# An LSTM layer behind a conditioned low-rank layer: recurrent products split by pairs of gates, bias of the projections moved to ScalarE

## Chip, cores and metric
One core of one Trainium2 chip. The metric is the device time of one execution in microseconds; the kernel before has a median of 2570.22 us in 3 runs (2569.73 to 2575.84).

## What is computed
Two layers in a row over x of shape (8, 512, 512), that is 8 sequences of 512 steps with 512 features. The first, short part makes low-rank weights from the condition and adds a two-matrix layer with a Gelu between. The second is an LSTM:

```python
xW = jnp.einsum('ntd,dg->ntg', x, Wx) + b
def step(carry, xw_t):
    prev_h, prev_c = carry
    a = xw_t + prev_h @ Wh
    i = jax.nn.sigmoid(a[:, :Hdim])
    f = jax.nn.sigmoid(a[:, Hdim:2 * Hdim])
    o = jax.nn.sigmoid(a[:, 2 * Hdim:3 * Hdim])
    g = jnp.tanh(a[:, 3 * Hdim:])
    next_c = f * prev_c + i * g
    next_h = o * jnp.tanh(next_c)
    return ((next_h, next_c), next_h)
```

`h0` is the condition, `c0` is zero, and the output is the layer's input plus all h. So 512 steps follow one another, and each needs h of the step before times Wh (512 x 2048).

## The kernel before
It has a setup of some 170 us (weights, condition, Wh cut into three bf16 parts, the first tile's work) and then one loop over the 512 steps, written out in full. 16 steps are a tile (`BT`).

The 512 hidden units are cut into two halves (`nh` 0 and 1) and four chunks `c` of 128 on the contraction side; chunks 0 and 1 are h of half 0, chunks 2 and 3 are h of half 1. h stands as three bf16 parts side by side in 32 columns, which are the stationary operand; the moving operand is one of three parts of Wh, 256 columns (four gates by 64 units) at a time. Four such matmuls fill the array's four column tiles (`tile_position`), and what is called a round below is these four. `products(c, nh)` is three rounds into the bank `ps_rec[nh]`. A step has eight of them, 96 matmuls, all on L535: with h of half 0 (L541) chunk 0 for both halves and chunk 1 for half 0; then, when h of half 1 is there (L545), chunks 2 and 3 for half 0, which finishes it, and chunks 2, 3 and 1 for half 1.

VectorE transposes a finished bank in blocks of 32 into `xw` (`turn_half`, L723), beside the projected inputs, and reduces both to the gate inputs (`gate_inputs`, L728). ScalarE makes the gates with one Tanh (L378). VectorE makes the gate products (L735) and the cell state (L740), ScalarE its tanh (L381), VectorE h and the rests for its bf16 parts (L745, L750, L754). Each instruction waits for the one before it by a semaphore, and the order of the two halves on VectorE is written out in `step`.

Into the gaps of the loop the next tile's first layer and projections are put as 96 small products in 16 slots, one slot a step (`prep`, all by L474 in column tiles, float32): u, mid, v, x1 and then eight pieces wx0 to wx7 of x @ Wx. ScalarE takes mid (Gelu, L340); VectorE takes the others: u and v with a mask (L706), x1 (L709), and each wx piece with its bias into the other `xw` (L717). `prep_taken` counts what was taken, and TensorE waits for it before it writes a bank again. Mid is in `ps_y`, u and v in `ps_ada[0]`, x1 in `ps_turn`, the wx pieces in turn in `ps_prep[0]` and `ps_prep[1]`. At a tile's end VectorE also transposes the next x (`turn_x`, L689) ahead of the step's first transpose and, one step later, the finished output (L696). In the last tile, which has nothing to prepare, TensorE runs four products of the identity on the whole array a step (`keep_warm`, L522).

Of the kernel before, what the change touches and what calls it, by code (L numbers as in the profile page):

```python
# [28 lines left out]
P = 128  # L29
F32 = mybir.dt.float32  # L30
BF16 = mybir.dt.bfloat16
ALU = mybir.AluOpType
# [5 lines left out]
PARTS = 3  # L38
GROUP = 32
NG = P // GROUP  # L40
WARM = 4
LN_EPS = 1e-5

# [24 lines left out]
def cond_residual_lstm(nc, x, cond, base_up, base_down, ln_gamma, ln_beta, w1, bias1, w2, bias2,  # L68
# [15 lines left out]
    with ExitStack() as ctx:  # L84
# [78 lines left out]
        ps_y = psum("ps_y")  # L163
        ps_ada = [psum("ps_ada0"), psum("ps_ada1")]
        ps_turn = psum("ps_turn")
        ps_mid = ps_y
        rank_x1_banks = ps_ada[0], ps_turn
        first_banks = ps_rec


        cond_loaded, small_loaded, consts_loaded = sem("cond_loaded"), sem("small_loaded"), sem("consts_loaded")
# [143 lines left out]
        @block.scalar  # L315
        def _(act):
            SIG = (GATES - 1) * D
            act.dma_start(ident[:], ident_in).then_inc(consts_loaded, 16)
            act.dma_start(pick[:], pick_in).then_inc(consts_loaded, 16)
            act.dma_start(mask[:], mask_in).then_inc(consts_loaded, 16)  # L320
            act.dma_start(bias2_sb[:], bias2.rearrange("(q c p r) -> p q c r", q=4, c=KC, r=R)).then_inc(consts_loaded, 16)
            act.wait_ge(ln_var, 1)
            nc.scalar.activation(stat[:, 3:4], stat[:, 2:3], ACT.Sqrt).then_inc(ln_root, 1)
            act.wait_ge(vecs_ready, 1)
            act.wait_ge(hid_mm, 1)
            act.wait_ge(cleared, 4)
            for l in range(KC):
                nc.scalar.activation(hid_t[:, l, 0:B], ps_prep[0][:, l * B:l * B + B], ACT.Gelu,
                                     bias=bias1_t[:, l:l + 1]).then_inc(hid_ready, 1)

            act.dma_start(up_raw, base_up.rearrange("(k p) l -> p k l", p=P)).then_inc(up_loaded, 16)
            for k in range(2):
                load_chunk(act, stages[k], wh, k, wh_loaded[k])
            for j in range(NG):
                act.dma_start(down_sb[GROUP * j:GROUP * j + GROUP],
                              base_down[P * j:P * j + P].rearrange("(k u) l -> u k l", u=GROUP)).then_inc(down_loaded, 16)

            def gelu_slot(m16):
                act.wait_ge(prep_mm, m16 + MID_SLOT + 1)
                nc.scalar.activation(mid_t.rearrange("p c t -> p (c t)"), ps_mid[:], ACT.Gelu).then_inc(prep_taken, 1)  # L340


            for k in range(KC):
                if k == KC - 1:
                    gelu_slot(0)
                st = stages[k % 2]
                act.wait_ge(wh_loaded[k % 2], 16 * NG * (k // 2 + 1))
                nc.scalar.mul(st[:, 0:SIG], st[:, 0:SIG], 0.5).then_inc(wh_halved, 1)
                act.wait_ge(wh_halved, k + 1)
                nc.scalar.copy(wh_parts[:, 0, k], st).then_inc(wh_part1, 1)  # L350
                act.wait_ge(wh_rest1, k + 1)
                nc.scalar.copy(wh_parts[:, 1, k], st).then_inc(wh_part2, 1)
                if k >= 1:
                    act.wait_ge(wh_split, k)
                    nxt = k + 1
                    if nxt < KC:
                        load_chunk(act, stages[nxt % 2], wh, nxt, wh_loaded[nxt % 2])
                    else:
                        load_chunk(act, stages[0], wx, 0, wx_loaded[0])
            act.wait_ge(wh_split, KC)  # L360
            load_chunk(act, stages[1], wx, 1, wx_loaded[1])

            act.wait_ge(up_turned, KC)
            for k in range(KC):
                st = stages[k % 2]
                act.wait_ge(wx_loaded[k % 2], 16 * NG * (k // 2 + 1))
                for g in range(GATES):
                    cols = slice(g * D, g * D + D)
                    nc.scalar.mul(by_fold(wx_sb[:, k, cols]), folded(st[:, cols]),
                                  2.0 if g == GATES - 1 else 1.0).then_inc(wx_folded, 1)  # L370
                if k + 2 < KC:
                    act.wait_ge(wx_folded, GATES * (k + 1))
                    load_chunk(act, st, wx, k + 2, wx_loaded[k % 2])

            def step(t, s, prepare):
                for nh in pair:
                    act.wait_ge(inputs_done[nh], t + 1)
                    nc.scalar.activation(gates[nh][:, 0:GATES * HG], inputs[nh], ACT.Tanh,  # L378
                                         scale=0.5).then_inc(gates_done[nh], 1)
                    act.wait_ge(c_done[nh], t + 1)  # L380
                    nc.scalar.activation(tanh_c[nh], gates[nh][:, GATES * HG:], ACT.Tanh,  # L381
                                         scale=0.5).then_inc(tanh_c_done[nh], 1)
                if prepare and s == MID_SLOT:
                    gelu_slot(t - s + BT)

            for t in range(T):
                step(t, t % BT, t < T - BT)


        @block.tensor  # L390
        def _(pe):
# [97 lines left out]
                return by_columns(dst, rank_weights[:, cols], rank_rhs, start=False,  # L489
                             stop=(l == KC - 1 or not together))  # L490

            def prep(m16, k, par, banks=rank_x1_banks):

                ps_rank, ps_x1 = banks
                for unit, i in SLOT[k]:
                    if unit == "u":
                        if i == 0:
                            pe.wait_ge(x_turned, m16 + 16)
                        last = by_columns(ps_rank[:, 0:TOK], rank_columns(2, i), x_t[:, i], start=(i == 0), stop=(i == KC - 1))
                    elif unit == "mid":  # L500
                        last = low_rank_matmul(i, ps_mid, down_sb, x_t, b2_t, u_m, m16 + TAKEN["u"])
                    elif unit == "v":
                        if i == 0:
# [15 lines left out]
            def keep_warm():  # L519

                for _ in range(WARM):
                    nc_mm(ps_mid[:, 0:P], ident[:], ident[:], start=True, stop=True)  # L522

            def recur(t):

# [1 line left out]

                def products(c, nh, first=False, final=False):  # L530
                    for w in range(PARTS):
                        rhs = wh_parts[:, w, c].rearrange("p (g c) -> p g c", g=GATES)
                        for j in range(NG):
                            u0 = P * j + HU * nh
                            last = nc_mm(ps_rec[nh][GROUP * j:GROUP * j + GROUP, 0:GATES * HU],  # L535
                                         h_bits[:, c, :, 1], rhs[:, :, u0:u0 + HU],
                                         start=(first and w == 0), stop=(final and w == PARTS - 1),
                                         tile_position=(0, GROUP * j))
                    return last

                pe.wait_ge(h_ready[0], t + 1)  # L541
                products(0, 1, first=True)
                products(0, 0, first=True)
                products(1, 0)
                pe.wait_ge(h_ready[1], t + 1)  # L545
                products(2, 0)
                products(3, 0, final=True).then_inc(rec_mm[0], 1)
                products(2, 1)
                products(3, 1)
                products(1, 1, final=True).then_inc(rec_mm[1], 1)  # L550

            def step(t, s, par, prepare):
                recur(t)
# [21 lines left out]
            for k in range(MID_SLOT + 1):  # L575
                prep(0, k, 0, first_banks)
            pe.wait_ge(prep_taken, TAKEN["mid"])
            x1_args = first_banks[1], up_t, mid_t, a1_t, v_m, TAKEN["v"], True
            for l in range(KC):
                for c in range(KC):  # L580
                    low_rank_matmul(l * (KC + 1) + c, *x1_args)
# [19 lines left out]
        def _(dve):  # L601
# [96 lines left out]
            def prep(m16, k, par, banks=rank_x1_banks):  # L698

                ps_rank, ps_x1 = banks  # L700
                for unit in FINISHED[k]:
                    if unit == "mid":
                        continue
                    dve.wait_ge(prep_mm, m16 + k + 1)
                    if unit in ("u", "v"):
# [1 line left out]
                    elif unit == "x1":  # L707
                        dve.wait_ge(x_turned, m16 + 16)
                        last = stt(x1_t[par].rearrange("p c t -> p (c t)"), x_t.rearrange("p c t -> p (c t)"), 2.0,  # L709
                                   ps_x1[:], ALU.mult, ALU.add)  # L710
                    else:
                        piece = int(unit[2:])
                        nh, g = divmod(piece, GATES)
                        dst = xw[par][:, nh, g * HC:g * HC + HC, :, LEAD:].rearrange("p c b t -> p c t b")
                        src = ps_prep[piece % 2][:, 0:HC * TOK].rearrange("p (c t b) -> p c t b", c=HC, b=B)
                        bias = gate_bias[:, nh, g].unsqueeze(2).unsqueeze(3).broadcast_to([P, HC, BT, B])
                        last = tt(dst, src, bias, ALU.add)  # L717
                    last.then_inc(prep_taken, BT + 1 - len(UNITS) if unit == UNITS[-1][0] else 1)


            def turn_half(t, s, par, nh):
                dve.wait_ge(rec_mm[nh], t + 1)
                nc.vector.transpose(xw[par][:, nh, :, :, s:s + LEAD], ps_rec[nh][:, 0:GATES * HU]).then_inc(turn_done[nh], 1)  # L723

            def gate_inputs(t, s, par, nh):

                dve.wait_ge(turn_done[nh], t + 1)
# [28 lines left out]
            def step(t, s, par, prepare, output):  # L756
                if s == 0 and prepare:
                    turn_x(t + BT)
                turn_half(t, s, par, 0)
                gate_inputs(t, s, par, 0)  # L760
                turn_half(t, s, par, 1)
                products(t, 0)
                cell(t, 0)
                gate_inputs(t, s, par, 1)
# [77 lines left out]
```

## Time and profile before

| | before |
|---|---|
| median of 3 runs | 2570.22 us |
| the profiled execution | 2566.32 us |
| its span | 2564.4 us |
| TensorE matmuls busy | 2349.3 us, 92% |
| weight loads busy | 2065.8 us, 81% |
| VectorE busy | 1912.5 us, 75% |
| ScalarE busy | 533.7 us, 21% |
| L535 matmuls | 49152 |
| L723 transposes | 1024 of 456 ns |
| L717 bias additions | 256 of 606 ns |

A busy share is an average over the whole span and counts time in which pipelined matmuls only drain. The groups by line tell the cost of one instruction and what ended the idle time before it. The timeline of a step tells what waited for what.

### The profile page before, as it was taken

What the parts mean: (1) busy time and instruction counts of PE and PEld (TensorE: products, weight loads), DVE (VectorE), ACT (ScalarE), POOL (GpSimd) and SP (SyncE); (2) the same over time, 40 slices, a digit from 0 to 9 for tenths busy, and PEclk for the clock granted to TensorE, in tenths of its full rate; (3) what the DMA queues carried; (4) which work ended last, traced back from release to release, by engine and by line L of the source; (5) the groups of instructions that cost most, each with busy time, mean ns of one, the idle gap of its engine ahead of it and who ended that gap; (6) DMA issues with size and microseconds to landing.
All of it is one profiled execution on the core that took longest, in us unless ns stands there. A gap on an engine that the chain in (4) does not pass through costs nothing. (4 is left out here: it accounts for less than half of the span.)

```text
span 2564.4 us, 168746 instructions
## 1 busy us (share of the span) xinstructions
PE 2349.3 (92%) x78569; PEld 2065.8 (81%) x78569; DVE 1912.5 (75%) x8168; ACT 533.7 (21%) x2115; POOL 33.2 (1%) x12
## 2 busy tenths in 40 slices
PE   5689999999999999999999999999999999999997
PEld 2368888888888888888888888888888888888886
DVE  2138777777877777787777777777777777777776
ACT  2212222222122222222222222222222122222221
POOL 2200000000000000000000000000000000000000
PEclk8889999999999999999999999999999999999999
DMA  9920000000000000000000000000000000000000
GB/s 309 323 91 5 13 13 13 13 13 13 6 12 13 13 13 13 13 6 11 13 13 13 13 13 7 10 13 13 12 13 13 8 9 13 13 12 13 8 8 7
DMA packets 55832, 72.91 MB, mean 28 GB/s; under 512 B 11396, under 2 KB 44368, under 8 KB 54104
## 3 DMA queue, kind: packets, MB, share of 16 engines
q1 hardware_dynamic: 50056, 51.44, 6.6%
q8 instruction: 614, 10.06, 1.7%
q10 hardware_dynamic: 5072, 10.67, 1.7%
q14 instruction: 90, 0.74, 0.1%
HBM read 53.69 MB, written 8.39 MB: 24 GB/s over the span
## 5 line engine op out<-in xcount | busy, mean ns | idle before, releaser
L535 PE MATMUL ps_rec<-wh_parts,h_sb 128*32 128x256 bf16 x49152 | 1463.8, 274 | 143.8 <-DVE h_sb L754 138.7
L535 PEld LDWEIGHTS ps_rec<-wh_parts,h_sb 128*32 128x32 bf16 x49152 | 1224.1, 97 | 375.5 <-DVE h_sb L754 318.4
L723 DVE STREAM_TRANSPOSE xw<-ps_rec 128x256 f32<-128x256 f32 x1024 | 466.9, 456 | 268.7 <-PE ps_rec L535 235.1
L378 ACT ACTIVATE gates<-w_sb 128x64 f32<-128x64 f32 x1024 | 263.3, 257 | 1403.6 <-DVE w_sb L728 1345.2
L474 PE MATMUL ps_prep<-pool_region,wx_sb 128*32 128x128 f32 x16384 | 498.0, 273 | 1.2 <-DVE pool_region L709 0.9
L474 PEld LDWEIGHTS ps_prep<-pool_region,wx_sb 128*32 128x32 f32 x16384 | 450.7, 110 | 3.6 <-issue 1.6
L728 DVE TENSOR_REDUCE w_sb<-xw 128x64 f32<-128x256 f32 x1024 | 426.5, 416 | 17.6
L381 ACT ACTIVATE w_sb<-gates 128x16 f32<-128x16 f32 x1024 | 221.6, 216 | 515.4 <-DVE gates L740 515.4
L745 DVE SCALAR_TENSOR_TENSOR h_sb<-gates,w_sb 128x16 f32<-128x16 f32 x1024 | 196.9, 192 | 144.4 <-ACT w_sb L381 144.4
L750 DVE TENSOR_TENSOR h_sb<-h_sb 128x16 f32<-128x16 f32 x1024 | 196.8, 192 | 34.9
L754 DVE TENSOR_TENSOR h_sb<-h_sb 128x16 f32<-128x16 f32 x1024 | 189.7, 185 | 17.5
L740 DVE SCALAR_TENSOR_TENSOR gates<-w_sb 128x16 f32<-128x16 f32 x1024 | 179.1, 175 | 17.6
L735 DVE SCALAR_TENSOR_TENSOR w_sb<-gates 128x32 f32<-128x32 f32 x1024 | 175.8, 172 | 0.0
L717 DVE TENSOR_TENSOR xw<-ps_prep,vecs_t 128x256 f32<-128x256 f32 x256 | 155.2, 606 | 11.1 <-PE ps_prep L474 11.1
L474 PE MATMUL ps_y<-pool_region,down_sb 128*32 128x128 f32 x4096 | 145.0, 273 | 0.0
L474 PE MATMUL ps_turn<-pool_region,up_t 128*32 128x128 f32 x3968 | 135.4, 273 | 0.0
L474 PEld LDWEIGHTS ps_y<-pool_region,down_sb 128*32 128x32 f32 x4096 | 114.1, 110 | 2.5 <-issue 2.4
L474 PEld LDWEIGHTS ps_turn<-pool_region,up_t 128*32 128x32 f32 x3968 | 110.2, 110 | 0.1
L773 DVE SCALAR_TENSOR_TENSOR w_sb<-h_sb,pool_region 128x32 f32<-128x32 f32 x512 | 105.0, 205 | 0.0
L428 PE MATMUL ps_ada<-w_sb,hid_t 128*32 128x256 f32 x512 | 61.7, 640 | 42.6 <-DMA w_sb<-in_L_cond_W_dram 40.5
L669 DVE COPY ada_row<-ps_ada 128x256 f32<-128x256 f32 x16 | 6.8, 424 | 118.0 <-PE ps_ada L428 118.0
L428 PEld LDWEIGHTS ps_ada<-w_sb,hid_t 128*32 128x32 f32 x512 | 19.1, 134 | 74.9 <-DMA w_sb<-in_L_cond_W_dram 43.2
(94 smaller groups left out, 554.4 us busy)
## 6 DMA issues: line engine op xcount, KB each, us to landing
w_sb<-in_L_cond_W_dram SPq DMA_DIRECT2D x16, 2048.0 KB, 26.2
x_sb<-in_x_dram SPq DMA_DIRECT2D x512, 16.0 KB
out_dram<-w_sb SPq DMA_DIRECT2D x512, 16.0 KB
xw<-in_L_cond_Wh_dram ACTq DMA_DIRECT2D x16, 256.0 KB, 12.4
xw<-in_L_cond_Wx_dram ACTq DMA_DIRECT2D x16, 256.0 KB, 9.3
pool_region<-in_L_cond_W_dram SPq DMA_DIRECT2D x1, 1024.0 KB, 6.4
wx_sb<-in_L_cond_base_up_dram ACTq DMA_DIRECT2D x1, 1024.0 KB, 13.9
down_sb<-in_L_cond_base_down_dram ACTq DMA_DIRECT2D x4, 256.0 KB, 25.1
```

Of the source, the lines that this page charges most:

```text
L378: nc.scalar.activation(gates[nh][:, 0:GATES * HG], inputs[nh], ACT.Tanh, scale=0.5).then_inc(gates_done[nh], 1)
L381: nc.scalar.activation(tanh_c[nh], gates[nh][:, GATES * HG:], ACT.Tanh, scale=0.5).then_inc(tanh_c_done[nh], 1)
L474: last = nc_mm(dst[cols], weights[:, cols], rhs, start=start, stop=stop, tile_position=(0, GROUP * g))
L535: last = nc_mm(ps_rec[nh][GROUP * j:GROUP * j + GROUP, 0:GATES * HU], h_bits[:, c, :, 1], rhs[:, :, u0:u0 + HU], start=(first and w == 0), ...
L717: last = tt(dst, src, bias, ALU.add)
L723: nc.vector.transpose(xw[par][:, nh, :, :, s:s + LEAD], ps_rec[nh][:, 0:GATES * HU]).then_inc(turn_done[nh], 1)
L728: nc.vector.tensor_reduce(inputs[nh].rearrange("p (k b) -> p k b", b=B), xw[par][:, nh, :, :, s + 1:s + 1 + LEAD], AX.X, ALU.add).then_inc ...
L735: stt(prods[nh], g[:, 0:2 * HG], 1.0, g[:, 3 * HG:5 * HG], ALU.add, ALU.mult).then_inc(prods_done[nh], 1)
L740: stt(gates[nh][:, 4 * HG:], prods[nh][:, HG:], 0.5, prods[nh][:, 0:HG], ALU.mult, ALU.add).then_inc(c_done[nh], 1)
L745: stt(h2[nh], by_chunk(gates[nh][:, 2 * HG:3 * HG]), 1.0, by_chunk(tanh_c[nh]), ALU.add, ALU.mult).then_inc(h_full[nh], 1)
L750: tt(rest1[nh], h2[nh], h2_hi[nh], ALU.subtract).then_inc(h_rest[nh], 1)
L754: tt(rest2[nh], rest1[nh], rest1_hi[nh], ALU.subtract).then_inc(h_ready[nh], 1)
```

## The change
The recurrent products go by pairs of gates. Each half has two banks, one for gates i and f and one for o and g (`rec_banks`); a product has 128 moving columns in place of 256, so a step has 192 matmuls. VectorE transposes each bank by itself, four transposes of 128x128 a step. The order on TensorE stays by what h is ready, but with the pairs inside: after the wait for h of half 1, chunks 2 and 3 of half 0 for the first pair and then for the second, and then chunks 1, 2 and 3 of half 1 for the first and the second pair.

The bias of the wx pieces is added by ScalarE, with an Identity activation for each 128 columns, two a piece, at the end of each step behind its last tanh. The banks of u, mid, v and x1 move to `ps_turn`, `ps_prep[0]` and `ps_prep[1]` (mid and x1 share theirs with wx pieces), with one more wait of TensorE ahead of mid.

```diff
+PAIR = GATES // 2
...
+        rec_banks = (ps_rec[0], ps_y), (ps_rec[1], ps_ada[1])
+
+        first_banks = ps_rec[0], ps_y, ps_rec[1]
+        later_banks = ps_turn, ps_prep[0], ps_prep[1]
...
+            def projection(m16, k, par):
+
+                for unit in FINISHED[k]:
+                    if unit.startswith("wx"):
+                        piece = int(unit[2:])
+                        nh, g = divmod(piece, GATES)
+                        act.wait_ge(prep_mm, m16 + k + 1)
+                        for c in range(HC):
+                            dst = xw[par][:, nh, g * HC + c, :, LEAD:].rearrange("p b t -> p t b")
+                            src = ps_prep[piece % 2][:, c * TOK:c * TOK + TOK].rearrange("p (t b) -> p t b", b=B)
+                            last = nc.scalar.activation(dst, src, ACT.Identity, bias=gate_bias[:, nh, g, c:c + 1])
+                        last.then_inc(prep_taken, BT + 1 - len(UNITS) if unit == UNITS[-1][0] else 1)
...
+                if prepare:
+                    projection(t - s + BT, s, 1 - par)
...
                     elif unit == "mid":
+                        if i == 0 and m16:
+                            pe.wait_ge(prep_taken, m16)
...
-                            last = nc_mm(ps_rec[nh][GROUP * j:GROUP * j + GROUP, 0:GATES * HU],
-                                         h_bits[:, c, :, 1], rhs[:, :, u0:u0 + HU],
+                            last = nc_mm(rec_banks[nh][i][GROUP * j:GROUP * j + GROUP, 0:PAIR * HU],
+                                         h_bits[:, c, :, 1], rhs[:, PAIR * i:PAIR * i + PAIR, u0:u0 + HU],
...
                 pe.wait_ge(h_ready[0], t + 1)
-                products(0, 1, first=True)
-                products(0, 0, first=True)
-                products(1, 0)
+                for i in pair:
+                    products(0, 1, i, first=True)
+                    products(0, 0, i, first=True)
+                    products(1, 0, i)
                 pe.wait_ge(h_ready[1], t + 1)
-                products(2, 0)
-                products(3, 0, final=True).then_inc(rec_mm[0], 1)
-                products(2, 1)
-                products(3, 1)
-                products(1, 1, final=True).then_inc(rec_mm[1], 1)
+
+                for i in pair:
+                    products(2, 0, i)
+                    products(3, 0, i, final=True).then_inc(rec_mm[0], 1)
+                for i in pair:
+                    products(1, 1, i)
+                    products(2, 1, i)
+                    products(3, 1, i, final=True).then_inc(rec_mm[1], 1)
...
-                        bias = gate_bias[:, nh, g].unsqueeze(2).unsqueeze(3).broadcast_to([P, HC, BT, B])
-                        last = tt(dst, src, bias, ALU.add)
...
-            def turn_half(t, s, par, nh):
-                dve.wait_ge(rec_mm[nh], t + 1)
-                nc.vector.transpose(xw[par][:, nh, :, :, s:s + LEAD], ps_rec[nh][:, 0:GATES * HU]).then_inc(turn_done[nh], 1)
+            def turn_gates(t, s, par, nh, i):
+                dve.wait_ge(rec_mm[nh], 2 * t + 1 + i)
+                lo = PAIR * HC * i
+                nc.vector.transpose(xw[par][:, nh, lo:lo + PAIR * HC, :, s:s + LEAD],
+                                    rec_banks[nh][i][:, 0:PAIR * HU]).then_inc(turn_done[nh], 1)
...
-                turn_half(t, s, par, 0)
+                turn_gates(t, s, par, 0, 0)
+                turn_gates(t, s, par, 0, 1)
                 gate_inputs(t, s, par, 0)
-                turn_half(t, s, par, 1)
+                turn_gates(t, s, par, 1, 0)
+                turn_gates(t, s, par, 1, 1)
```

## Rows read from the trace of the kernel before

**Rows 1.** The page's first part, and the granted clock in 40 slices

```profile
PE 2349.3 (92%) x78569; PEld 2065.8 (81%) x78569; DVE 1912.5 (75%) x8168; ACT 533.7 (21%) x2115; POOL 33.2 (1%) x12
...
PEclk8889999999999999999999999999999999999999
```

**Rows 2.** Groups by line: operation, shapes, count | busy us, mean ns | idle before, releaser

```profile
L535 PE MATMUL ps_rec<-wh_parts,h_sb 128*32 128x256 bf16 x49152 | 1463.8, 274 | 143.8 <-DVE h_sb L754 138.7
L535 PEld LDWEIGHTS ps_rec<-wh_parts,h_sb 128*32 128x32 bf16 x49152 | 1224.1, 97 | 375.5 <-DVE h_sb L754 318.4
L723 DVE STREAM_TRANSPOSE xw<-ps_rec 128x256 f32<-128x256 f32 x1024 | 466.9, 456 | 268.7 <-PE ps_rec L535 235.1
...
L717 DVE TENSOR_TENSOR xw<-ps_prep,vecs_t 128x256 f32<-128x256 f32 x256 | 155.2, 606 | 11.1 <-PE ps_prep L474 11.1
...
L696 DVE STREAM_TRANSPOSE w_sb<-w_sb 128x512 f32<-128x512 f32 x32 | 22.5, 702 | 0.1
```

**Rows 3.** The instructions of L723: ns min/median/max, first and last start

```profile
L723 DVE STREAM_TRANSPOSE xw<-ps_rec x1024: 406/455/474, 172.1 to 2553.8; 128x256 f32<-128x256 f32 x171
```

**Rows 4.** Timeline of a step amid a tile: start, length us, instruction [idle before]

```profile
1041.33 0.22 ACT L381 ACTIVATE w_sb<-gates 128x16 f32<-128x16 f32 x1 [0.47 <-DVE gates L740]
...
1042.28 1.54 PEld L535 LDWEIGHTS ps_rec<-wh_parts,h_sb 128*32 128x32 bf16 x60 [0.15 <-DVE h_sb L754]
1043.17 0.46 DVE L723 STREAM_TRANSPOSE xw<-ps_rec 128x256 f32<-128x256 f32 x1 [0.30 <-PE ps_rec L535]
1043.66 0.42 DVE L728 TENSOR_REDUCE w_sb<-xw 128x64 f32<-128x256 f32 x1
...
1044.12 0.26 ACT L378 ACTIVATE gates<-w_sb 128x64 f32<-128x64 f32 x1 [2.57 <-DVE w_sb L728]
1044.15 0.46 DVE L723 STREAM_TRANSPOSE xw<-ps_rec 128x256 f32<-128x256 f32 x1
1044.53 0.15 DVE L735 SCALAR_TENSOR_TENSOR w_sb<-gates 128x32 f32<-128x32 f32 x1
...
1045.88 2.86 PE L535 MATMUL ps_rec<-wh_parts,h_sb 128*32 128x256 bf16 x96 [0.25 <-DVE h_sb L754]
...
1046.91 1.54 PEld L535 LDWEIGHTS ps_rec<-wh_parts,h_sb 128*32 128x32 bf16 x60 [0.15 <-DVE h_sb L754]
```

**Rows 5.** Timeline early in the first tile, first transposes of two steps without L717

```profile
176.76 0.47 DVE L723 STREAM_TRANSPOSE xw<-ps_rec 128x256 f32<-128x256 f32 x1 [0.64 <-PE ps_rec L535]
...
181.39 0.45 DVE L723 STREAM_TRANSPOSE xw<-ps_rec 128x256 f32<-128x256 f32 x1 [0.83 <-PE ps_rec L535]
```

**Rows 6.** Timeline at a tile's end, from one second-half load to the next

```profile
916.38 0.60 DVE L717 TENSOR_TENSOR xw<-ps_prep,vecs_t 128x256 f32<-128x256 f32 x1
916.39 1.54 PEld L535 LDWEIGHTS ps_rec<-wh_parts,h_sb 128*32 128x32 bf16 x60 [0.15 <-DVE h_sb L754]
917.07 0.71 DVE L689 STREAM_TRANSPOSE pool_region<-x_sb 128x512 f32<-128x512 f32 x1
...
921.33 1.54 PEld L535 LDWEIGHTS ps_rec<-wh_parts,h_sb 128*32 128x32 bf16 x60 [0.16 <-DVE h_sb L754]
```

**Rows 7.** Timelines: eight float32 matmuls in column tiles, and eight on the whole array

```profile
1002.16 0.39 PE L474 MATMUL ps_y<-pool_region,down_sb 128*32 128x128 f32 x8
...
2497.98 1.16 PE L522 MATMUL ps_y<-ident 128*128 128x128 f32 x8
```

**Rows 8.** Timeline of 1036.595 to 1036.630 us, the start of a step's products

```profile
1036.60 0.12 PEld L535 LDWEIGHTS ps_rec<-wh_parts,h_sb 128*32 128x32 bf16 x8 [0.52 <-DVE h_sb L754]
1036.61 0.29 PE L535 MATMUL ps_rec<-wh_parts,h_sb 128*32 128x256 bf16 x4 [0.25 <-DVE h_sb L754]
```

**Rows 9.** Groups of ScalarE by line and shape

```profile
L378 ACT ACTIVATE gates<-w_sb 128x64 f32<-128x64 f32 x1024 | 263.3, 257 | 1403.6 <-DVE w_sb L728 1345.2
L381 ACT ACTIVATE w_sb<-gates 128x16 f32<-128x16 f32 x1024 | 221.6, 216 | 515.4 <-DVE gates L740 515.4
...
L328 ACT ACTIVATE hid_t<-ps_prep,vecs_t 128x8 f32<-128x8 f32 x4 | 0.7, 268 | 0.0
```

More of the change, by code:

```diff
@@ L165, in cond_residual_lstm @@
         ps_turn = psum("ps_turn")
-        ps_mid = ps_y
-        rank_x1_banks = ps_ada[0], ps_turn
-        first_banks = ps_rec
+        rec_banks = (ps_rec[0], ps_y), (ps_rec[1], ps_ada[1])
+        first_banks = ps_rec[0], ps_y, ps_rec[1]
+        later_banks = ps_turn, ps_prep[0], ps_prep[1]
         cond_loaded, small_loaded, consts_loaded = sem("cond_loaded"), sem("small_loaded"), sem("consts_loaded")
@@ L336, in _, with gelu_slot @@
                               base_down[P * j:P * j + P].rearrange("(k u) l -> u k l", u=GROUP)).then_inc(down_loaded, 16)
-            def gelu_slot(m16):
+            def gelu_slot(m16, ps_mid):
                 act.wait_ge(prep_mm, m16 + MID_SLOT + 1)
@@ L344, in _ @@
                 if k == KC - 1:
-                    gelu_slot(0)
+                    gelu_slot(0, first_banks[1])
                 st = stages[k % 2]
@@ L373, in _, with step @@
                     load_chunk(act, st, wx, k + 2, wx_loaded[k % 2])
-            def step(t, s, prepare):
+            def projection(m16, k, par):
[9 more added lines that the diff above has]
+                        last.then_inc(prep_taken, BT + 1 - len(UNITS) if unit == UNITS[-1][0] else 1)
+            def step(t, s, par, prepare):
                 for nh in pair:
@@ L383, in step @@
                 if prepare and s == MID_SLOT:
-                    gelu_slot(t - s + BT)
+                    gelu_slot(t - s + BT, later_banks[1])
+                if prepare:
+                    projection(t - s + BT, s, 1 - par)
+            act.wait_ge(bias_doubled, 1)
+            for k in range(X1_SLOT + 1, BT):
+                projection(0, k, 0)
             for t in range(T):
-                step(t, t % BT, t < T - BT)
+                step(t, t % BT, t // BT % 2, t < T - BT)
         @block.tensor
@@ L490, in low_rank_matmul, with prep @@
                              stop=(l == KC - 1 or not together))
-            def prep(m16, k, par, banks=rank_x1_banks):
-                ps_rank, ps_x1 = banks
+            def prep(m16, k, par, banks=later_banks):
+                ps_rank, ps_mid, ps_x1 = banks
                 for unit, i in SLOT[k]:
@@ L521, in keep_warm, with products @@
                 for _ in range(WARM):
-                    nc_mm(ps_mid[:, 0:P], ident[:], ident[:], start=True, stop=True)
+                    nc_mm(later_banks[1][:, 0:P], ident[:], ident[:], start=True, stop=True)
             def recur(t):
-                def products(c, nh, first=False, final=False):
+                def products(c, nh, i, first=False, final=False):
                     for w in range(PARTS):
@@ L577, in _ @@
             pe.wait_ge(prep_taken, TAKEN["mid"])
-            x1_args = first_banks[1], up_t, mid_t, a1_t, v_m, TAKEN["v"], True
+            x1_args = first_banks[2], up_t, mid_t, a1_t, v_m, TAKEN["v"], True
             for l in range(KC):
@@ L696, in turn_y, with prep @@
                 nc.vector.transpose(blocks_of_32(y_sb), y_t[par]).then_inc(y_turned, 16)
-            def prep(m16, k, par, banks=rank_x1_banks):
-                ps_rank, ps_x1 = banks
+            def prep(m16, k, par, banks=later_banks):
+                ps_rank, ps_mid, ps_x1 = banks
                 for unit in FINISHED[k]:
-                    if unit == "mid":
+                    if unit == "mid" or unit.startswith("wx"):
                         continue
@@ L710, in prep @@
                                    ps_x1[:], ALU.mult, ALU.add)
[L711 to L715, printed above, removed]
-                        bias = gate_bias[:, nh, g].unsqueeze(2).unsqueeze(3).broadcast_to([P, HC, BT, B])
-                        last = tt(dst, src, bias, ALU.add)
-                    last.then_inc(prep_taken, BT + 1 - len(UNITS) if unit == UNITS[-1][0] else 1)
-            def turn_half(t, s, par, nh):
-                dve.wait_ge(rec_mm[nh], t + 1)
-                nc.vector.transpose(xw[par][:, nh, :, :, s:s + LEAD], ps_rec[nh][:, 0:GATES * HU]).then_inc(turn_done[nh], 1)
+                    last.then_inc(prep_taken, 1)
+            def turn_gates(t, s, par, nh, i):
[3 more added lines that the diff above has]
+                                    rec_banks[nh][i][:, 0:PAIR * HU]).then_inc(turn_done[nh], 1)
             def gate_inputs(t, s, par, nh):
-                dve.wait_ge(turn_done[nh], t + 1)
+                dve.wait_ge(turn_done[nh], 2 * t + 2)
                 nc.vector.tensor_reduce(inputs[nh].rearrange("p (k b) -> p k b", b=B),
```

## Prediction

> **What bounds the kernel now.** I read the page first. TensorE's matmuls are busy 92% of the span and VectorE 75% [rows 1], which looks as if TensorE were the bound. But the recurrent products of L535 carry 1463.8 us of that and still stand 143.8 us idle behind VectorE's L754, and the transposes of L723 stand 235.1 us idle behind L535 [rows 2]: two engines wait for each other in turn, a loop. So the timeline of single steps decides. The transposes run from 172.1 to 2553.8 us [rows 3], two a step and some 1.0 us apart: 511 steps in 2380.7 us, 4.66 us each. Nearly the whole span is this loop, and the work before it (170 us) is not touched in anything that matters.
>
> One step in the middle of a tile, told from 1042.28, where TensorE loads for the products that need the second half of h [rows 4]: the first transpose (half 0) starts at +0.89, its reduce at +1.38, the second transpose (half 1) at +1.87, the gate product L735 of half 0 at +2.25, TensorE's next first products at +3.60, and the next such load at +4.63. Three things are to be seen. First, TensorE stood 0.15 us idle before that load (1042.28, and again 1046.91), waiting for L754 of half 1. Second, the second transpose is not held by VectorE: the reduce before it began 0.49 us earlier and lasts 0.42. It starts when TensorE's last product is done. Third, L735 starts 0.38 us after that transpose, although ScalarE's gates are ready at 1044.12 + 0.26 = 1044.38: here VectorE's own transpose holds it. So the loop is: h of half 1 ready, 15 rounds of products, transpose of half 1, L735, and from there 2.38 us of small operations to h of half 1 again.
>
> The bias addition L717 (0.61 us, 256 times [rows 2]) comes ahead of that first transpose, and VectorE still idles 0.30 us between [rows 4]; in a step without it the same idle is 0.83 us and the step is as long (181.39 after 176.76, 4.63 us) [rows 5]. Taking L717 off VectorE is worth nothing there. At a tile's end it is different: L717 and the transpose of x (L689, 0.71 us) stand in one row before the first transpose, which comes late, and that loop takes 916.39 to 921.33, 4.94 us: 0.30 us lost, 31 times [rows 6].
>
> **The products.** The 96 pairs of load and matmul of a step (256 columns) become 192 pairs of 128 columns: the same columns, twice the records. Four column tiles of the array run side by side, so I count rounds of four. From first to second transpose there are 9 rounds in 1044.15 - 1043.17 = 0.98 us: 0.109 us a round, and 6 rounds to the first transpose leave a tail of 0.89 - 0.65 = 0.24 us. 256 columns at the granted 2.4 GHz (the clock row, 9, its full mark, in every slice but the first three [rows 1]) are 0.1067 us, so 0.0023 us of a round is fixed. A half round should take r = 0.0533 + 0.0023 = 0.0556 us; if nothing is fixed, 0.0545. No row shows a bf16 column tile of 128 columns, so this has a bound from above too. (a) The float32 records of L474 have 128 columns; eight, two rounds, take 0.39 us [rows 7], and one bf16 record of 256 columns 0.27 us [rows 2], so a round of them is no quicker, some 0.11 us. That could be a limit by instruction; but on the whole array the keep-warm records of the same 128 float32 columns take 1.16 us for eight [rows 7]. One of those takes as long as a round of four in column tiles, so it is streaming time that sets both, and not the count of records. (b) After a wait, eight loads and four matmuls start within 0.03 us [rows 8]: handing out queued records costs 2 to 3 ns each, and a half round has eight, some 20 ns of 56. What rows can't show is how fast the queue is refilled: now 8 records a 0.109 us, after it 8 in 0.056. (c) A load is shown as 97 ns [rows 2], but the first matmul starts 0.01 us after the first load [rows 8]; so most of those 97 ns is latency that overlaps, and I take it as hidden. The ends for r are 0.0545 and 0.109 us; I take 0.0556, nearest to what (a) to (c) show.
>
> On this the Trainium skill has a rule that speaks against the change. "TensorE: Matmul & The Clock Gate", section Back-to-back issue gap, gives about 81 ns per matmul at 128 columns for a stream of pairs of load and matmul, and 56 ns without loads. Its loads fill 128 columns; those here have 32. By 81 ns the step would be 5.7 us and the time about 3130 us.
>
> **The transposes.** Two of 128x256 (456 ns) become four of 128x128. A 128x512 takes 702 ns [rows 2], so 256 more elements are 0.25 us; a 128x128 should take 0.33 us, and hold VectorE 0.38 - 0.12 = 0.25 us. Ends: half of 0.38, 0.19, and all of it, 0.38. With r: first at 6r + 0.24 = 0.57, second at 12r + 0.24 = 0.90, so the reduce at 1.27 (now 1.38); third possible at 21r + 0.24 = 1.40 but VectorE is in the reduce until 1.64; fourth at 30r + 0.24 = 1.90, VectorE free at 1.89. So the fourth starts about when the one of half 1 does now, and L735 follows 0.25 us later at 2.15 instead of 2.25. ScalarE's gates come at 1.27 + 0.42 + 0.03 + 0.26 = 1.98, in time. From L735 on nothing changes: 2.38 us. The step is 30r + 0.24 + 0.25 + 2.38 = 4.54 us instead of 4.64, a gain of 0.096, times 511: 49 us.
> The other loop, over h of half 0: all 48 half rounds, then 0.24 + 0.25, then L735 to TensorE's first products (3.60 - 2.25 = 1.35): 48r + 1.84 = 4.51 us. It is just shorter, so it doesn't bind. Prep products (seven a step, 14 rounds of 0.11 us, 1.54 us) lie in TensorE's gap between its last product and +3.60, and keep 0.3 us of slack. The gain is 0 at r = 0.058: 2.5 ns more on a half round and nothing is left.
>
> **The bias on ScalarE.** A piece becomes two activations of 128x128. One with a bias from a tile, out of PSUM, takes 268 ns at 8 elements; 16 and 64 elements differ by 41 ns, 0.85 ns each [rows 9]; so 268 + 102 = 0.37 us, 0.74 us a piece. Lower end: the second overlaps but for its 128 x 0.85 ns, 0.48 us; upper end: VectorE's 606 ns for the same strided output and one more instruction's 268, 0.87 us. It runs behind the step's last tanh (1041.33 + 0.22) to 1042.3 or 1042.4; ScalarE is idle until 1044.12 [rows 4], so 1.6 us of slack hide it, and TensorE's next write to that bank is two pieces on. Gelu and Tanh alternate in the loop without a table load in the rows, and an identity should not bring one.
> At the tile's end VectorE now waits for ScalarE's last piece ahead of L689: it starts at about 916.55 instead of 917.07, is out of the way at 917.2, and the second transpose (917.29) and with it the loop is nearly free. Of 0.30 us I count 0.15 back (ends 0 and 0.30): 31 x 0.15 = 5 us. Start: the last piece costs about 0.1 us more, nothing. The new banks and waits of u, mid, v and x1: mid now waits for the tile before to be taken whole, which ScalarE has done 1 us before TensorE comes there.
>
> **Sum.** 49 + 5 = 54 us. The profiled execution took 2566.3 us (span 2564.4 and 1.9 around it), so 2512; the median lies 3.9 above it, so 2516 us. Within this case: r = 0.0545 and 0.23 us of VectorE for a transpose give 0.15 a step and 9 us at the ends, 2484; a gain of 0.05 a step gives 2545.
>
> **Rivals.**
> Same time (0.05): r near 0.058, gain eaten: 2562 to 2578.
> Load in sight (0.11), slower: if a 32-column load (13 ns at 2.4 GHz) is no longer hidden, because the next load waits for the running matmul's start and the matmul is now half as long, r = 0.069, the loop over half 0 binds, 48r + 1.84 = 5.15 us, +0.51 x 511 = +261: 2830. It decides from r = 0.058 on. For it: the load starts only with the matmul before it. Against: today it leaves no trace in 0.109.
> Load's whole 97 ns as the floor of a round (0.07): 48 x 0.097 + 1.84 = 6.50, 3520 us. Against it: the 0.01 us of rows 8. The 81 ns of the Trainium skill's section, named above, lie between these two cases; no row has a bf16 round of 128 columns.
> Records delivered no faster than now (0.13): r = 0.109, 7.07 us, +1242: 3810. For it: no row has more than 8 records in 0.109 us outside a burst, and float32 and bf16 have the same rate. Against: the whole-array row.
> Dear transposes (0.04): if 128x128 holds VectorE as long as 128x256, the chain of reduce and four transposes binds, L735 at 2.52, +0.27 x 511 = +138: 2708.
> Forecast: 0.60.
>
> The range must reach from 2484 over the cases up to the load in sight, 2830, which holds 0.80; the likeliest case's own range is 2484 to 2545. Faster by over 0.3% (7.7 us, about what a measurement of this kernel tells from no change) 0.60, within 0.05, slower 0.35.
>
> **What would show it.** L535 with 98304 matmuls, whose 192 loads take about 2.7 us a step; four transposes of about 330 ns, the fourth starting 1.9 us after the second-half load; L735 0.25 us behind it; activations of 0.37 us in ScalarE's gap; steps at a tile's end only some 0.15 us longer. Loads that spread over 3.3 us or more a step, with VectorE idle longer before its transposes, would prove it wrong; so would a table load in the loop.

## The result and the profile after

The changed kernel takes 3860.42 us (3848.24 to 3862.6, 4 runs) against 2569.97 us, ratio 1.5001, 95% interval 1.4979 to 1.5023: half as slow again. The forecast was 2516 us. L557 is now what L535 was, L743 the transposes (L723), L749 the reduce (L728), L756 the gate product (L735), L387 the bias on ScalarE.

The page after: engines, clock and the instruction queue of part 3, then the groups of the products, transposes and bias (busy us, mean ns | idle before, releaser).

```profile
span 3845.3 us, 268299 instructions
...
PE 2553.6 (66%) x127721; PEld 2250.7 (59%) x127721; DVE 1942.3 (51%) x8936; ACT 712.9 (19%) x2627; POOL 33.3 (1%) x12
...
PEclk8999999999999999999999999999999999999999
...
q8 instruction: 997, 16.33, 1.8%
...
L557 PE MATMUL ps_rec<-wh_parts,h_sb 128*32 128x128 bf16 x49152 | 1142.3, 221 | 619.9 <-issue 576.4
L557 PEld LDWEIGHTS ps_rec<-wh_parts,h_sb 128*32 128x32 bf16 x49152 | 868.7, 98 | 777.4 <-issue 662.1
L743 DVE STREAM_TRANSPOSE xw<-ps_rec 128x128 f32<-128x128 f32 x1024 | 325.7, 318 | 1124.4 <-PE ps_rec L557 1124.3
L557 PE MATMUL ps_ada<-wh_parts,h_sb 128*32 128x128 bf16 x24576 | 609.0, 220 | 233.8 <-issue 233.8
...
L387 ACT ACTIVATE xw<-ps_prep,vecs_t 128x128 f32<-128x128 f32 x512 | 189.4, 474 | 224.0 <-PE ps_prep L494 224.0
```

TensorE and VectorE are busy for a smaller share than in [rows 1]. The mean granted clock is 0.981 of full against 0.990 in the kernel before, a 1% that can't explain a time half as long again. VectorE now idles 1124 us behind the products in one group alone (before: 235.1 in all [rows 2]), and the products themselves idle with the releaser "issue": the profile shows nothing of another engine that TensorE waits for. In [rows 2] most of the idle time of L535 was put down to VectorE's L754 (138.7 of 143.8 us). The word "issue" is the finding, and the timeline shows its shape (start, length us, instruction [idle before]):

```profile
2001.48 0.23 PEld L557 LDWEIGHTS ps_rec<-wh_parts,h_sb 128*32 128x32 bf16 x15 [1.30 <-issue]
...
2001.93 0.32 DVE L743 STREAM_TRANSPOSE xw<-ps_rec 128x128 f32<-128x128 f32 x1 [3.65 <-PE ps_rec L557]
2001.95 0.59 PEld L557 LDWEIGHTS ps_rec<-wh_parts,h_sb 128*32 128x32 bf16 x36
...
2002.45 0.59 PEld L557 LDWEIGHTS ps_ada<-wh_parts,h_sb 128*32 128x32 bf16 x36
...
2005.50 0.92 PEld L494 LDWEIGHTS ps_prep<-pool_region,wx_sb 128*32 128x32 f32 x36 [2.06 <-issue]
```

Where TensorE works it is as quick as forecast: from 2001.95 to 2002.45 it does 9 half rounds, 0.056 us each. Then it stops, amid products and amid prep products alike. Here are the stretches from one restart to the next (length, then busy us and records of PE, PEld, DVE, ACT and POOL, then clock, busy share of the DMA engines, GB/s):

```profile
2001.47:2005.49 4.03, 2.24 (x128) 1.97 (x128) 3.12 (x15) 0.95 (x4) 0.00 (x0) 1.00 0.01 4
2005.49:2008.97 3.48, 2.52 (x128) 2.35 (x128) 0.43 (x3) 0.75 (x2) 0.00 (x0) 1.00 0.02 5
2008.97:2012.44 3.48, 2.34 (x128) 2.08 (x128) 2.88 (x13) 0.83 (x4) 0.00 (x0) 1.00 0.02 5
2012.44:2015.92 3.48, 2.52 (x128) 2.35 (x128) 1.41 (x5) 0.87 (x3) 0.00 (x0) 1.00 0.02 5
```

Each stretch has 128 matmuls and 128 loads, 256 records exactly (a record is one matmul or one load in the trace), whatever they compute. In the whole loop the same holds: after the first 170 us TensorE passes such an end of 256 records 987 times, and at 957 of them it stands for over 0.1 us, 1395 us in all; in the kernel before it does so at 7 of 602, 1 us in all.

The page's instruction queue q8 has 997 packets of 16.33 MB, 16.4 KB each; 2 x 127721 = 255442 records of TensorE are 256 for each packet, 64 bytes a record. So TensorE's program comes in blocks of 256 records, and a block comes 3.5 to 4.0 us after the one before. A step of the changed kernel has 384 + 112 = 496 records, 1.94 blocks (the 112 are prep's: a tile has 112 small products and not 96, so seven a step, each two rounds of four loads and four matmuls); the step takes (3845.3 - 170) / 512 = 7.2 us, 3.7 us a block. A packet's own transfer is 0.018 x 16 x 3845.3 / 997 = 1.1 us of that.

The trace also has the packets' times, and one stretch cut at them shows the rest (columns as above):

```profile
2008.97:2010.11 1.14, 1.13 (x82) 1.13 (x85) 0.75 (x3) 0.00 (x0) 0.00 (x0) 1.00 0.00 0
2010.11:2011.11 1.00, 1.00 (x61) 0.94 (x48) 0.97 (x5) 0.26 (x1) 0.00 (x0) 1.00 0.06 16
2011.11:2012.44 1.33, 0.21 (x8) 0.00 (x0) 1.17 (x7) 0.57 (x3) 0.00 (x0) 1.00 0.00 0
```

At 2008.97 TensorE begins a block. For 1.14 us nothing is transferred, then one packet in 1.00 us (0.06 is one of 16 DMA engines), and 1.33 us after its end TensorE goes on with the next block. Over all blocks the medians are the same: 1.14 us from the start of a block to the start of the next packet, and 2.42 us from there to the next block. So the next block is fetched only when TensorE is in the one before, and its records are through in less than the 3.5 us that this takes. In the loop of no kernel here do two of these packets begin less than 3.2 us apart. The DMA engines are busy 1 to 2% of the stretches, so no crowd of other transfers holds the packet up. What the 1.14 and the 1.33 us consist of, no row shows.

The Trainium skill knows these blocks: "Runtime: NRT & Kernel Launch", section Instruction fetch mechanics, has the program refilled in 16 KiB blocks of 256 instructions, which the trace confirms. It also calls the cost of crossing from one to the next mostly hidden, because instructions are issued more slowly than blocks come. Here the measurement says otherwise: 256 records are issued in about 2 us and the block takes 3.5 or more.

### The profile page after: what moved, and what is told of

Same layout as the page of the kernel before. It is cut to its first block and busy times, and to the rows that moved or that the text cites. A ratio compares the mean times of both kernels' runs of the same rounds, so it can differ in the third digit from the quotient of the medians.

```text
span 3845.3 us, 268299 instructions
## 1 busy us (share of the span) xinstructions
PE 2553.6 (66%) x127721; PEld 2250.7 (59%) x127721; DVE 1942.3 (51%) x8936; ACT 712.9 (19%) x2627; POOL 33.3 (1%) x12
## 3 DMA queue, kind: packets, MB, share of 16 engines
q8 instruction: 997, 16.33, 1.8%
## 5 line engine op out<-in xcount | busy, mean ns | idle before, releaser
L557 PE MATMUL ps_rec<-wh_parts,h_sb 128*32 128x128 bf16 x49152 | 1142.3, 221 | 619.9 <-issue 576.4
L557 PEld LDWEIGHTS ps_rec<-wh_parts,h_sb 128*32 128x32 bf16 x49152 | 868.7, 98 | 777.4 <-issue 662.1
L743 DVE STREAM_TRANSPOSE xw<-ps_rec 128x128 f32<-128x128 f32 x1024 | 325.7, 318 | 1124.4 <-PE ps_rec L557 1124.3
L557 PE MATMUL ps_ada<-wh_parts,h_sb 128*32 128x128 bf16 x24576 | 609.0, 220 | 233.8 <-issue 233.8
L557 PE MATMUL ps_y<-wh_parts,h_sb 128*32 128x128 bf16 x24576 | 605.9, 220 | 96.0 <-issue 96.0
L557 PEld LDWEIGHTS ps_ada<-wh_parts,h_sb 128*32 128x32 bf16 x24576 | 448.0, 97 | 261.1 <-issue 261.1
L557 PEld LDWEIGHTS ps_y<-wh_parts,h_sb 128*32 128x32 bf16 x24576 | 460.3, 97 | 116.9 <-issue 116.9
L749 DVE TENSOR_REDUCE w_sb<-xw 128x64 f32<-128x256 f32 x1024 | 426.5, 417 | 17.5
L743 DVE STREAM_TRANSPOSE xw<-ps_ada 128x128 f32<-128x128 f32 x512 | 164.5, 321 | 279.1 <-PE ps_ada L557 278.1
L387 ACT ACTIVATE xw<-ps_prep,vecs_t 128x128 f32<-128x128 f32 x512 | 189.4, 474 | 224.0 <-PE ps_prep L494 224.0
L743 DVE STREAM_TRANSPOSE xw<-ps_y 128x128 f32<-128x128 f32 x512 | 164.5, 321 | 56.2 <-PE ps_y L557 49.7
L756 DVE SCALAR_TENSOR_TENSOR w_sb<-gates 128x32 f32<-128x32 f32 x1024 | 175.0, 171 | 0.0
```

Source lines behind the costliest of these rows:

```text
L387: last = nc.scalar.activation(dst, src, ACT.Identity, bias=gate_bias[:, nh, g, c:c + 1])
L557: last = nc_mm(rec_banks[nh][i][GROUP * j:GROUP * j + GROUP, 0:PAIR * HU], h_bits[:, c, :, 1], rhs[:, PAIR * i:PAIR * i + PAIR, u0:u0 + HU ...
L743: nc.vector.transpose(xw[par][:, nh, lo:lo + PAIR * HC, :, s:s + LEAD], rec_banks[nh][i][:, 0:PAIR * HU]).then_inc(turn_done[nh], 1)
L756: stt(prods[nh], g[:, 0:2 * HG], 1.0, g[:, 3 * HG:5 * HG], ALU.add, ALU.mult).then_inc(prods_done[nh], 1)
```

## The experiments

**Which part of the change.** Each part alone:

```diff
 bias_on_act: before, with
+                        for c in range(HC):
+                            last = nc.scalar.activation(dst, src, ACT.Identity, bias=gate_bias[:, nh, g, c:c + 1])
 split_alone: after, with
+                        last = tt(dst, src, bias, ALU.add)
```

> The kernel before with the second part of the change alone: ScalarE adds the bias, banks, products and transposes as before. Prediction's step: nothing amid a tile, 0 to 0.30 us at each of 31 tile ends, so 2561 to 2570 us against 2570. If instead the move of the bias is what made the changed kernel slow (ScalarE late, TensorE waiting for its banks), this one is hundreds of us slower.

> The changed kernel with the bias back on VectorE, so the products by pairs alone. Theory of the records (496 records of TensorE a step, some 3.6 to 3.7 us for each 256): 3850 to 3900 us, as the changed kernel. If the bias has a share in the loss, clearly under 3800.

bias_on_act: 2561.46 us against 2569.66, ratio 0.9973 (0.9962 to 0.9984). split_alone: 3797.86 us in a single run, which left it open whether 60 us belong to the bias. So both once more on one chip:

> The changed kernel once more, on the same chip as the next: 3860 us as measured. If the time of a block of instructions differs from chip to chip, it comes out with split_alone_again, 3790 to 3870.

> The products by pairs with the bias on VectorE, beside the changed kernel on one chip. One look gave 3798 against the changed kernel's 3860. If the block supply alone sets the time, both within 0.5% here; if the bias on ScalarE costs something while blocks are late (ScalarE's pieces 0.75 us behind TensorE's late prep products), this one is 40 to 70 us faster.

3877.25 and 3879.47 us: no difference (ratios to before 1.5091 and 1.5103, intervals overlapping). The whole loss is the products by pairs. The 2% between sets of runs (3798, 3860, 3877, 3879) lie in the blocks: split_alone stood 1357 us at the block ends and split_alone_again 1425, 68 of the 81 us by which their spans differ, while the kernel before moved by 0.1% in the same sets. Why blocks come later in one set than in another isn't shown; the chips differed. What bias_on_act gains stands in its timeline at a tile's end, to be held against [rows 6] (L765 is what L754 was, the last operation that makes h ready):

```profile
915.47 0.73 ACT L385 ACTIVATE xw<-ps_prep,vecs_t 128x128 f32<-128x128 f32 x2
...
916.04 0.19 DVE L765 TENSOR_TENSOR h_sb<-h_sb 128x16 f32<-128x16 f32 x1
...
916.28 0.71 DVE L707 STREAM_TRANSPOSE pool_region<-x_sb 128x512 f32<-128x512 f32 x1
917.17 0.45 DVE L734 STREAM_TRANSPOSE xw<-ps_rec 128x256 f32<-128x256 f32 x1 [0.18 <-PE ps_rec L553]
...
920.68 0.19 DVE L765 TENSOR_TENSOR h_sb<-h_sb 128x16 f32<-128x16 f32 x1
```

ScalarE's two activations (0.73 us together) are through at 916.20, so VectorE comes to the transpose of x at 916.28 without a wait, and the first transpose waits for TensorE again and not for VectorE. From L765 to L765 the loop takes 4.64 us, as amid a tile, where it took 4.94 [rows 6]. The whole 0.30 us a tile's end came back: 31 x 0.30 = 9 us, measured 8.

**Records or columns.** The kernel before, with matmuls of 8 columns into an unused bank put behind the prep products, nothing else changed:

```diff
                     prep(t - s + BT, s, 1 - par)
+                    for i in range(N):              # N = 12, 24, 96
+                        lo = GROUP * (i % NG)
+                        nc_mm(ps_ada[1][lo:lo + GROUP, 0:8], wh_parts[:, 0, 0, 0:GROUP], wh_parts[:, 0, 0, 0:8],
+                              start=True, stop=True, tile_position=(0, lo))
```

> The kernel before with 24 matmuls of 8 columns a step added behind the prep products, into a bank that nothing reads: 48 records more (304 to 352), hardly any columns. Theory of the records: 352/256 x 3.6 = 4.95 us a step in place of 4.64, so 2700 to 2780 us. Theory of the columns (what counts is streaming time; 6 rounds of at most 0.03 us lie in TensorE's gap of 0.3 us): no change, 2570 to 2580.

> As tiny24 with 96 such matmuls, 192 records more (496 a step), the number of records of the changed kernel with the wide products of the one before. Theory of the records: 496/256 x 3.7 = 7.2 us a step, 3750 to 3860 us, like the changed kernel. Theory of the columns: 24 rounds of 0.025 to 0.03 us overrun the gap by at most 0.45 us, so at most 2800.

> As tiny24 with 12 matmuls of 8 columns a step: 24 records more, 328 a step. Page theory (TensorE's instructions come in blocks of 256, each some 3.5 to 3.7 us after the one before, and the rest of the step hides that only while a step asks for less): 328/256 x 3.6 = 4.61 us, just at the step's 4.64, so 2580 to 2640 us, the foot of the slope that tiny24 (2766) stands on. If every added record costs the same time, one eighth of the 1215 us of tiny96: 2720.

| kernel | records a step | packets of q8 | span | time |
|---|---|---|---|---|
| before | 304 | 614 | 2564.4 | 2569.97 |
| tiny12 | 328 | 660 | 2614.0 | 2618.91 |
| tiny24 | 352 | 707 | 2764.1 | 2765.97 |
| tiny96 | 496 | 986 | 3783.1 | 3784.97 |
| changed kernel | 496 | 997 | 3845.3 | 3860.42 |

tiny24 and tiny96 are single runs; tiny12's ratio is 1.019 (1.0168 to 1.0211). With the record count of the changed kernel and the wide products of the one before, tiny96 is as slow as the changed kernel within 2%. The time bends: 1.1 us for each packet from before to tiny12, 3.2 from tiny12 to tiny24, then (3783.1 - 2764.1) / (986 - 707) = 3.65 us for each. That is a supply that a step hides while it asks for less than about 4.64 / 3.65 x 256 = 325 records, by this estimate, and the kernel before stood at 304. TensorE's waits in tiny96 have the same name as in the changed kernel (in total us, times, longest):

```profile
PEld ps_rec L535 <- issue: 680.0, 434, 2.4
PE ps_rec L535 <- issue: 557.6, 432, 2.1
```

One experiment told nothing:

> The kernel before with 48 empty instructions of TensorE's sequencer a step in place of tiny24's 48 records: the same number of instructions, nothing for the array. Page theory: about tiny24's 2766 us, or more where an empty instruction takes time of its own. If only loads and matmuls count (the array's queue): 2570 us.

2566.59 us; but its page has 614 packets and 168746 instructions like the kernel before, so the empty instructions weren't in the program that ran. That instructions other than loads and matmuls count toward a block alike wasn't tried.

**Fewer records under the same products.** Prep products as one matmul on the whole array in place of four column tiles:

```diff
-                for g in range(NG):
-                    cols = slice(GROUP * g, GROUP * g + GROUP)
-                    last = nc_mm(dst[cols], weights[:, cols], rhs, start=start, stop=stop, tile_position=(0, GROUP * g))
-                return last
+                return nc_mm(dst, weights, rhs, start=start, stop=stop)
```

> The kernel before with each prep product as one matmul on the whole array in place of four in column tiles: 28 records a step in place of 112, the same streaming time. Theory of the records: the kernel before asks for 304/256 x 3.6 = 4.3 us of records in a step of 4.64, so it isn't limited and this one stays at 2560 to 2580 us, unless the change of array mode costs something in the gap. If the kernel before is limited by records too, it gets faster by over 20 us.

> The changed kernel with the same prep products on the whole array: 412 records a step in place of 496, all recurrent products and transposes as changed. Theory of the records: 412/256 x 3.7 = 5.95 us a step, 3200 to 3290 us. Theory that the loss lies in the narrow products themselves (loads in sight, dearer rounds): about as the changed kernel, 3800 to 3860, since the prep products lie in a gap.

before_whole 2573.04 us, ratio 1.002 (1.0011 to 1.003): the kernel before wasn't limited by records, and its prep products are no quicker in this way. after_whole 3256.36 us, ratio 1.2671 (1.2634 to 1.2709): taking 84 records a step out of work that lies in a gap gained 604 us, and its page says why:

```profile
q8 instruction: 830, 13.60, 1.7%
```

167 packets fewer, 604.1 us less span, 3.62 us each.

**Is the forecast's step there once the supply is not in the way?** To keep the changed products behind h of half 1 and bring the records down to about the old number, prep went onto the whole array as in after_whole, and the products of h of half 0 were merged into wide ones that go to an unused bank. Part of the recurrent sum is left out. The columns streamed are the same in split_few; split_fewer leaves out 3 rounds of 256 too:

```diff
                 pe.wait_ge(h_ready[0], t + 1)
-                for i in pair:
-                    products(0, 1, i, first=True)
-                    products(0, 0, i, first=True)
-                    products(1, 0, i)
+                wide(0, 2)          # 3 rounds of 512 columns
+                wide(1, 1)          # 3 rounds of 256 columns; not in split_fewer
```

> The changed kernel with prep on the whole array and the products that wait for h of half 0 (9 rounds of 256 columns) done as 3 rounds of 512 and 3 of 256 columns into a bank that nothing reads, so half of the recurrent sum is left out; columns streamed are the same. 316 records a step, 316/256 x 3.6 = 4.45 us. This takes the limit by records away and leaves the forecast's loop: 30 half rounds of 0.0556 us, four transposes, 4.54 us a step, about 2516 us. If the split costs something else, over 2570; if VectorE or ScalarE bind, between.

> split_few without the 3 rounds of 256 columns of chunk 1 for half 0 (they went to a bank that nothing reads, so the output is that of split_few): 292 records a step, 1.14 blocks, 4.1 us. Page theory: the 87 us that TensorE still lost at block ends in split_few go, and the forecast's loop is left: 4.54 us a step, 2516 to 2530 us. If split_few's excess over the forecast is something else, it stays at 2600 or more.

split_few 2618.49 us, ratio 1.0198 (1.0175 to 1.0222); split_fewer 2549.23 us, ratio 0.992 (0.9903 to 0.9937). Neither reached 2516. The timeline of split_few, a step without a stop:

```profile
2006.28 0.34 PEld L554 LDWEIGHTS ps_rec<-wh_parts,h_sb 128*32 128x32 bf16 x24 [0.15 <-DVE h_sb L778]
...
2006.86 0.33 DVE L746 STREAM_TRANSPOSE xw<-ps_rec 128x128 f32<-128x128 f32 x1 [0.32 <-PE ps_rec L554]
...
2007.19 0.32 DVE L746 STREAM_TRANSPOSE xw<-ps_y 128x128 f32<-128x128 f32 x1
...
2007.55 0.42 DVE L752 TENSOR_REDUCE w_sb<-xw 128x64 f32<-128x256 f32 x1
2007.89 0.31 DVE L746 STREAM_TRANSPOSE xw<-ps_rec 128x128 f32<-128x128 f32 x1
...
2008.20 0.32 DVE L746 STREAM_TRANSPOSE xw<-ps_ada 128x128 f32<-128x128 f32 x1
2008.44 0.15 DVE L759 SCALAR_TENSOR_TENSOR w_sb<-gates 128x32 f32<-128x32 f32 x1
...
2009.79 0.40 PE L564 MATMUL ps_ada<-wh_parts,h_sb 128*32 128x512 bf16 x4
...
2010.82 0.34 PEld L554 LDWEIGHTS ps_rec<-wh_parts,h_sb 128*32 128x32 bf16 x24 [0.15 <-DVE h_sb L778]
```

From the load at 2006.28: transposes at +0.58, +0.91, +1.61, +1.92, reduce at +1.27, gate product at +2.16, TensorE's next products at +3.51. The forecast had 0.57, 0.90, 1.64, 1.90, 1.27, 2.15 and 3.50. So the loop as worked out exists: 4.54 us from load to load (2010.82 - 2006.28). What is missing to 2516 is for the most part still the blocks: in split_fewer one falls late amid the last products,

```profile
2009.28 0.35 PE L554 MATMUL ps_ada<-wh_parts,h_sb 128*32 128x128 bf16 x11 [0.33 <-issue]
...
2009.67 0.32 DVE L745 STREAM_TRANSPOSE xw<-ps_ada 128x128 f32<-128x128 f32 x1 [0.54 <-PE ps_ada L554]
```

and the last transpose starts 1.19 us after the step's first reduce (2008.48), where it was 0.65 us a step earlier (2004.58 after 2003.93). A block that is needed amid a burst is late even where the mean demand (292 records a step, 1.14 blocks, 4.1 us) is below the step. Counted over the loop (stands of over 0.1 us), split_fewer stands 48 us at 86 ends of 256 records and split_few 87 us at 134; to 2516 us they miss 33 and 102. Not every stop lengthens its step, so this covers the 33 and most of the 102, and leaves some 15 us of split_few without a cause shown.

**A version that beats both.** The kernel before left TensorE idle 0.15 us ahead of the second-half load [rows 4]. One round fits there, without a record more. This is bias_on_act with:

```diff
                 products(1, 0)
+                products(1, 1, parts=range(1))
                 pe.wait_ge(h_ready[1], t + 1)
...
-                products(1, 1, final=True).then_inc(rec_mm[1], 1)
+                products(1, 1, final=True, parts=range(1, PARTS)).then_inc(rec_mm[1], 1)
```

> bias_on_act with one of the 15 rounds that follow the wait for h of half 1 (chunk 1, first part, half 1) put ahead of that wait, where TensorE stood idle 0.15 us: no record more. Loop over h of half 1: 14 x 0.109 + 0.24 + 0.38 + 2.38 = 4.53 us; loop over h of half 0: 24 x 0.109 + 0.24 + 0.38 + 1.35 = 4.59 us, which binds: 0.05 us a step, 2530 to 2540 us against bias_on_act's 2561. If block supply binds already at 304 records a step, no gain.

2547.7 us, ratio 0.9914 (0.9898 to 0.993) against the kernel before, 14 us under bias_on_act, where 21 to 31 were expected. The loop over h of half 0 binds, as expected, but at 4.60 and 4.63 us in turn:

```profile
2000.02 2.52 PEld L553 LDWEIGHTS ps_rec<-wh_parts,h_sb 128*32 128x32 bf16 x96 [0.56 <-DVE h_sb L766]
...
2002.00 0.45 DVE L735 STREAM_TRANSPOSE xw<-ps_rec 128x256 f32<-128x256 f32 x1 [0.89 <-PE ps_rec L553]
...
2002.87 0.45 DVE L735 STREAM_TRANSPOSE xw<-ps_rec 128x256 f32<-128x256 f32 x1
...
2003.25 0.17 DVE L747 SCALAR_TENSOR_TENSOR w_sb<-gates 128x32 f32<-128x32 f32 x1
...
2004.62 2.52 PEld L553 LDWEIGHTS ps_rec<-wh_parts,h_sb 128*32 128x32 bf16 x96 [0.55 <-DVE h_sb L766]
...
2009.25 2.52 PEld L553 LDWEIGHTS ps_rec<-wh_parts,h_sb 128*32 128x32 bf16 x96 [0.56 <-DVE h_sb L766]
```

24 rounds and the tail give 2.85 as worked out (2002.87 - 2000.02); from the gate product to the next products it is 1.37 to 1.39 where 1.35 was put in.

## Why the prediction was wrong

**The products: the term r of the sum was right; the step that failed was the refill of TensorE's queue, which the sum put at nothing.** The prediction named it itself, "What rows can't show is how fast the queue is refilled", and then took r = 0.0556 for the whole step, with 0.60 on it, without a term for the refill. r is 0.056 (the changed kernel, 2001.95 to 2002.45). What sets the step is another term that the sum didn't have: blocks of 256 records at 3.65 us, 1.94 of them a step. And a row could have pointed to it. The page of the kernel before has, in its part 3, a line that was not among the rows chosen:

```profile
q8 instruction: 614, 10.06, 1.7%
```

614 packets for 2 x 78569 records are 256 records each, one packet in (2564.4 - 170) / 602 = 4.0 us. Doubling the records of the products makes it 192 more a step; the question to ask was whether a packet can come every 4.54 / 1.94 = 2.3 us, and nothing in the trace said so. Its packets never begin less than 3.2 us apart, but at 8 records a 0.109 us its products used up a block in no less than 3.5 us, so that alone couldn't have decided it. The packet's own transfer (0.017 x 16 x 2564.4 / 614 = 1.1 us) would have allowed it, so the row bounds the cost only from below, but it would have given this rival a place and a point from which it decides.

**The rival "records delivered no faster than now" came out** in size (3810 against 3860) and in sign. Its mechanism did not: it had each round at 0.109 us. A round takes 0.056, and the time is lost in stops of 1 to 2 us between blocks. It had 0.13, and "float32 and bf16 have the same rate" was the weaker half of its case; argument (a) against it, from the whole array, shows only that no record is slow, and was read as if it spoke of the supply. That its price came near is luck: 8 records in 0.109 us, the streaming time of a round, make 256 in 3.49 us, and a block comes in 3.48 for another reason. The load in sight, the load's whole 97 ns as a floor and the 81 ns a round that stood between them are excluded by the same 0.056 (loads of 32 columns here). Dear transposes are excluded too: they take 318 ns (0.33 forecast), and hold VectorE 0.24 us (2008.20 to 2008.44 in split_few; forecast 0.25).

**The loop over h of half 1 and the gain of 0.096 us a step** are as worked out, shown in split_few, but in no kernel that computes everything: the products by pairs need 384 records a step by themselves, 1.5 blocks, 5.5 us.

**The bias on ScalarE:** hidden, no table load, nothing amid a tile, as forecast. That its 0.74 us for two activations came out (0.73 to 0.75) is luck: one is 474 ns and not 0.37 us, and two overlap, which the sum didn't have. At a tile's end 0.30 us came back where 0.15 was counted, the upper end: 8 us measured, 5 counted. VectorE's transpose of x starts 0.24 us behind the start of the last operation on h (916.28 after 916.04), where the forecast's 916.55 is 0.40 behind (L754 at 916.15 in the kernel before): it doesn't have to wait for ScalarE, whose activations begin behind its tanh at 915.47.

## What to carry to other kernels

Besides time and columns, count TensorE's records: loads and matmuls of a step, divided by 256, times some 3.6 us, is a floor of the step, and the page's instruction queue shows how near a kernel is to it (here 304 records in 4.64 us, with the edge at about 325). Splitting matmuls for an earlier start is paid in records, and so is work in a gap: on a kernel past the edge, four column tiles merged into one whole-array matmul gained 604 us though no stream got shorter. An idle of TensorE put down to "issue" in the midst of unbroken work, once every 256 records, is the sign.

## What was not expected of the hardware

Blocks of 256 records reach TensorE no faster than one in 3.5 us (3.48 in three stretches running, 3.65 in the mean), while their transfer takes 1.1 us: the packet of the next block begins only 1.14 us after TensorE is in the one before, and TensorE goes on 2.42 us later. The cost sets in softly, 1.1 us a packet just past the edge, for a block needed within a burst is late before the mean is (tiny12 stands 87 us at 282 block ends). The same program moved by 2% between sets of runs once it hung on this supply (split_alone, 3798 and 3879 us), where the kernel before moved by 0.1%.
